# A causal-attention pipeline re-timed: the output copy ahead of the maxima, its transposes beside the first value burst, keys split a group later, the first maxima sent sooner

## The chip, the cores and the metric

The kernel runs on one core of a Trainium2 chip. The metric is the device time of one execution in microseconds (us). Before the change three runs took 2449.93, 2450.47 and 2459.86 us, median 2450.47.

## The reference

The program is a stack of eight stages over x of 8 batches, 512 tokens and 128 channels: four mixture-of-experts stages (moe) that the change leaves alone, and four attention stages. Of these one, attn0, is not causal and takes keys and values from a convolved sequence of half the length:

```python
xd = lax.conv_general_dilated(xd, conv_w, window_strides=(REDUCTION,), padding=[(1, 1)], ...)
k = xd @ k_w.T + k_b
v = xd @ v_w.T + v_b
...
att = jnp.einsum('bhnd,bhmd->bhnm', q, k) * scale
att = jax.nn.softmax(att, axis=-1)
```

The other three are causal, with 16 heads of 8 channels and 512 keys each:

```python
scores = jnp.einsum('bhqd,bhkd->bhqk', q, k)
scores = jnp.where(causal, scores, neg)
attn = jax.nn.softmax(scores, axis=-1)
ctx = jnp.einsum('bhqk,bhkd->bhqd', attn, v)
hidden = resid + (ctx @ o_w + o_b)
```

The stages run as moe0, attn0, moe0, attn1f, moe1, attn1, attn1f, moe1. attn1f normalises twice, by the layer's outer and inner norm.

## The kernel before

`attention()` (L144) does one attention stage. The work is cut into 32 groups u = 4b + g: batch b of 8, head group g of four heads. A group's scores are computed in chunks (a key block of 128 rows for one or two heads): 8 chunks in attn0, 12 in the causal stages. Softmax subtracts exact row maxima, which are found from a second set of products ("max tiles") two groups ahead: TensorE (PE) makes a max tile (L230), VectorE (DVE) reduces it (L474), PE transposes the maxima (max_T, L239), ScalarE (ACT) copies them negated (nm, L407), GpSimd (POOL) splits them into three bf16 parts (`max_split`, L556 to L562), and SyncE (SP) sends the parts as three rows into qa (`put_max`, L634), so that the score product itself subtracts them. Queries and keys are split into bf16 parts too (`split`, L531 to L537), written to scratch memory (`write_parts`, L616: six transfers for q, six for k) and loaded back by head group (`load`, L626: two for qa, two for ka).

The order of PE, ACT and DVE is written by hand: `order(u)` (L177) gives for each chunk index i "score i" of group u, "max i" of group u + 2, and then those events whose entry in the table `when` is i. The events of a group are value_p (the last key blocks of the group before), o_out (ACT copies that group's output to osb, L413), o_T (four transposes of osb, L296), ctx_T and out (projection of a batch's context, L303 and L310), max_T and nm (of group u + 1), x_T (transposes of the normalised rows of batch b + 2, L248), q, k, v (L254, L261, L266) and value0, value1 (products with the first key blocks, L284). Score chunks use a ring of three PSUM banks, max tiles another. All other products share one bank, MISC, and `take_misc()` waits until its last reader has copied it out:

```python
if name == "o_T":
    pe.wait_ge(*s.o_free.at(n + 1))
    take_misc()
```

In a plain group the last user of MISC ahead of o_T is max_T, whose reader is nm. Score 0 of a group waits for its three put_max transfers (L321), max tile 0 for the four transfers of its `load` (L225). In attn0 DVE also does the convolution (L451 to L457) between x_T and k.

POOL and SP have their own loops over u. POOL does `max_split(u+1)` first, then a spread of the values (L545), in g=2 the normalisation of batch b + 2 (L570, L572), and in g=3 both splits of batch b + 2. SP does `put_max(u+1)`, in g=0 and g=1 the loads of batch b + 1, and in g=3 both writes of batch b + 2.

Of the kernel before, what the change touches and what calls it, by code (L numbers as in the profile page):

```python
# [27 lines left out]
BF16 = mybir.dt.bfloat16  # L28
I32 = mybir.dt.int32
ALU = mybir.AluOpType  # L30
# [7 lines left out]
H, D = 16, 8  # L38
# [14 lines left out]
KMAX = ROWS  # L53
KSC = MROW + 3


# [87 lines left out]
def attention(nc, k, w, src, dst, causal, twice=False):  # L144
# [8 lines left out]
    if causal:  # L153
        chunks = ([(0, (h,), 512) for h in (0, 1, 2, 3)] + [(1, (h,), 384) for h in (0, 1, 2, 3)]
                  + [(kb, heads, S - kb * P) for kb in (2, 3) for heads in ((0, 2), (1, 3))])
        maxes = ([(3, (h,), 512) for h in (1, 0, 3, 2)] + [(2, (h,), 384) for h in (1, 0, 3, 2)]
                 + [(qb, heads, (qb + 1) * P) for qb in (1, 0) for heads in ((1, 3), (0, 2))])
        when = {"x_T": 0, "value_p": 1, "max_T": 1, "nm": 2, "q": 3, "o_out": 3, "o_T": 5, "value0": 6, "k": 7,
                "ctx_T": 7, "v": 7, "value1": 9, "out": 9}
        early, late = ((0,), (1,)), (2, 3)  # L160
    else:
        chunks = [(kb, (h,), 512) for kb in range(KB) for h in (0, 1, 2, 3)]
        maxes = [(qb, heads, nk) for qb in range(TB) for heads in ((1, 3), (0, 2))]
        when = {"x_T": 0, "value_p": 1, "max_T": 1, "nm": 2, "q": 2, "o_out": 3, "o_T": 4, "value0": 5, "k": 5,
                "ctx_T": 5, "v": 5, "out": 7}
        early, late = ((0,),), (1,)
# [10 lines left out]
    def order(u):  # L177

        b, g = u // G, u % G
        events = [("value_p", u - 1), ("o_out", u - 1), ("o_T", u - 1)] if u else []
        if u and g == 0:
            events += [("ctx_T", b - 1), ("out", b - 1)]
        if u + 1 < U:
            events += [("max_T", u + 1), ("nm", u + 1)]
# [15 lines left out]
    with nc.Block() as block:  # L202
# [166 lines left out]
        def _(act):  # L369
# [9 lines left out]
            def copy(name, n):  # L379
# [13 lines left out]
                if name == "q":  # L393
                    act.wait_ge(*s.q_full.at(n + 1))
                    if n >= 1:
                        act.wait_ge(*s.pq_ready.at(2 * n - 1))
                    nc.scalar.activation(k.q32, PS[:, MISC, :], ACT.Identity, bias=w.qb).then_inc(s.q_free.h, 1)
                if name == "k":
                    act.wait_ge(*s.k_full.at(n + 1))
                    if n >= 1:  # L400
                        act.wait_ge(*s.pq_ready.at(2 * n))
                    nc.scalar.activation(k.k32[:, 0:nk], PS[:, MISC, 0:nk], ACT.Identity, bias=w.kb).then_inc(s.k_free.h, 1)
# [33 lines left out]
        def _(dve):  # L436
# [40 lines left out]
            def tail(name, n):  # L477
# [11 lines left out]
                if name == "out":  # L489
# [7 lines left out]
            for b in range(2):  # L497
                norm(b)
                if conv and b == 0:
                    convolve(b)  # L500
                if b == 0:
                    value_rows(b)
            if conv:
# [19 lines left out]
        def _(pool):  # L523
            def split(side, b):

                full, n = (k.q32, S) if side == 0 else (k.k32[:, 0:nk], nk)
                pool.wait_ge(*(s.q_free if side == 0 else s.k_free).at(b + 1))
                if side == 0 and b >= 1:
                    pool.wait_ge(*s.parts_written.at(16 * 2 * NPROD * b))
                hi, mid, lo = (k.parts[:, side, j, 0:n] for j in range(3))  # L530
                pool.tensor_copy(hi, full).then_inc(s.sp_hi.h, 1)  # L531
                pool.wait_ge(*s.sp_hi.at(2 * b + side + 1))
                pool.tensor_tensor(k.rest[:, 0:n], full, hi, ALU.subtract).then_inc(s.sp_rest.h, 1)
                pool.wait_ge(*s.sp_rest.at(2 * b + side + 1))
                pool.tensor_copy(mid, k.rest[:, 0:n]).then_inc(s.sp_mid.h, 1)
                pool.wait_ge(*s.sp_mid.at(2 * b + side + 1))
                pool.tensor_tensor(lo, k.rest[:, 0:n], mid, ALU.subtract).then_inc(s.pq_ready.h, 1)  # L537
                pool.wait_ge(*s.pq_ready.at(2 * b + side + 1))

# [65 lines left out]


        @block.sync
        def _(sp):
            def write_parts(b):
                if b >= 1:  # L610
                    for g in range(G):
                        sp.wait_ge(*s.qk_landed[g].at(64 * b))
                for side, parts, n, scratch in ((0, Q_PARTS, S, k.q_dram), (1, K_PARTS, nk, k.k_dram)):
                    sp.wait_ge(*s.pq_ready.at(2 * b + side + 1))
                    for r, part in enumerate(parts):
                        sp.dma_start(scratch[r, :, :, 0:n].rearrange("d h t -> h d t"),  # L616
                                     k.parts[:, side, part, 0:n]).then_inc(s.parts_written.h, 16)

            def load(b, g):
                sp.wait_ge(*s.parts_written.at(16 * 2 * NPROD * (b + 1)))  # L620
                if b >= 2:
                    sp.wait_ge(*s.sc_full.at((4 * (b - 2) + g + 1) * NCH))
                for arr, scratch, n in ((k.qa, k.q_dram, S), (k.ka, k.k_dram, nk)):
                    for half in range(2):
                        heads = scratch[:, :, g * HG:(g + 1) * HG, 0:n].rearrange("r d (s f) t -> (r d) f s t", f=2)
                        sp.dma_start(arr[half * HALF:half * HALF + ROWS, b % 2, g, :, 0:n],  # L626
                                     heads[:, half, :, :]).then_inc(s.qk_landed[g].h, 16)
# [30 lines left out]
        s.oT_full: U, s.oT_free: U, s.rec_done: U, s.vs_ready: U, s.sc_full: U * NCH, s.pt_ready: U * NCH,  # L658
        s.sp_hi: 2 * B, s.sp_rest: 2 * B, s.sp_mid: 2 * B, s.pq_ready: 2 * B, s.parts_written: 16 * 2 * NPROD * B,
    }  # L660
# [394 lines left out]
class Signals:  # L1055


    def __init__(self, new):
# [18 lines left out]
        self.sp_hi, self.sp_rest, self.sp_mid = new("sp_hi"), new("sp_rest"), new("sp_mid")  # L1077
        self.pq_ready = new("pq_ready")
        self.parts_written = new("parts_written")

# [45 lines left out]
def program(nc, a, out):  # L1126
    ctx = ExitStack()
    with ctx:
        def sb(name, shape, dt=F32):
            return ctx.enter_context(nc.sbuf_tensor(name, [P] + shape, dt))  # L1130
# [29 lines left out]
        k.q32, k.k32 = sb("q32", [S])[:, :], sb("k32", [S])  # L1160
        k.rest = sb("rest", [S])
        k.parts = sb("parts", [2, 3, S], BF16)
# [28 lines left out]

        k.q_dram = nc.dram_tensor("q_parts", (NPROD, D, H, S), BF16).ap()
        k.k_dram = nc.dram_tensor("k_parts", (NPROD, D, H, S), BF16).ap()
        ROWS_Y = 2 * T
# [175 lines left out]
```

## Time and profile before

| | |
|---|---|
| median of three runs | 2450.47 us |
| profiled execution, its own time | 2460.15 us |
| its span, first to last instruction | 2458.4 us |
| PE busy | 1729.0 us, 70% |
| DVE busy | 1359.7 us, 55% |
| ACT busy | 1022.8 us, 42% |
| POOL busy | 907.4 us, 37% |
| L375, the exponentials, 1408 of them | 714.8 us |
| o_T on PE (L296): idle time ahead of it | 88.2 us |

The engines wait for each other through semaphores, so a share of busy time says little. What counts is which wait ends last in a group: a row of the timeline shows in square brackets how long its engine stood still ahead of it and who is taken to have released it. The releaser is inferred, and where an instruction waits for two things, only one is named. The clock of PE is the granted one, 1.00 for 2.4 GHz and 0.50 for 1.2 GHz.

### The profile page before, as it was taken

To read this page: it belongs to the slowest core of one execution; us is meant where nothing else is said; L and a number is where in the kernel's file an instruction comes from. 1 tells how busy PE (TensorE), PEld (TensorE's weight loads), DVE (VectorE), ACT (ScalarE), POOL (GpSimd) and SP (SyncE) were. 2 spreads that over 40 slices of the span, in tenths; PEclk is the share of its full clock that TensorE was granted. 3 is DMA by queue.
4 is the path that set the end of the run, shared out by engine and by line. 5 is a ranking of instruction groups with operands and counts; after the bars stand their busy time and mean duration, and the time that the engine had idled before them with its cause. 6 is when DMAs were issued, how large, how long until landed. Compare 5 with 4: busy or idle time off the path is not lost. (4 is left out here: it accounts for less than half of the span.)

```text
span 2458.4 us, 47327 instructions
## 1 busy us (share of the span) xinstructions
PE 1729.0 (70%) x17550; PEld 1041.4 (42%) x17552; DVE 1359.7 (55%) x2997; ACT 1022.8 (42%) x2086; POOL 907.4 (37%) x1420
## 2 busy tenths in 40 slices
PE   3426777755449898962786399999589989845873
PEld 2322232324425455542554155555345555533652
DVE  5544566655257667657111577677466766585113
ACT  1112555541116666640222056666346666611220
POOL 1223434301433544300776234432144454103772
PEclk9965799885759999975899589999779999956896
DMA  6132122201522132100332432221032223011444
GB/s 199 43 111 78 51 68 60 60 20 44 143 78 80 54 93 67 54 28 27 78 90 66 120 87 72 80 80 55 14 92 83 77 60 86 16 52 39 79 89 125
DMA packets 223566, 178.23 MB, mean 72 GB/s; under 512 B 32967, under 2 KB 211279, under 8 KB 222976
## 3 DMA queue, kind: packets, MB, share of 16 engines
q1 hardware_dynamic: 213120, 157.50, 22.4%
q0 software_dynamic: 10240, 17.96, 3.6%
q8 instruction: 133, 2.18, 0.4%
q14 instruction: 73, 0.60, 0.1%
HBM read 104.47 MB, written 72.35 MB: 72 GB/s over the span
## 5 line engine op out<-in xcount | busy, mean ns | idle before, releaser
L474 DVE TENSOR_REDUCE mx<-PS 128x2 f32<-128x512 f32 (+3 forms) x1408 | 803.0, 613 | 384.5 <-PE PS L215 287.3
L375 ACT ACTIVATE pt<-PS 128x512 f32<-128x512 f32 (+2 forms) x1408 | 714.8, 532 | 451.4 <-PE PS L215 324.8
L327 PE MATMUL PS<-qa,ka 51*128 51x512 bf16 (+3 forms) x1792 | 504.5, 323 | 40.8 <-ACT pt L375 16.3
L230 PE MATMUL PS<-ka,qa 48*128 48x256 bf16 (+3 forms) x2048 | 520.8, 314 | 11.8 <-DMA ka<-k_parts 9.5
L284 PE MATMUL PS<-pt,vs 128*32 128x512 f32 (+3 forms) x3584 | 359.6, 494 | 2.3 <-ACT pt L375 2.1
L215 PE MATMUL PS<-mask_q,identh 64*128 64x128 bf16 (+1 forms) x3072 | 360.4, 209 | 0.0
L215 PE MATMUL PS<-mask_k,identh 64*128 64x64 bf16 (+1 forms) x3072 | 346.2, 204 | 0.0
L985 POOL DMA_INDIRECT pt<-xn_rows,idx x160 | 165.6, 1035 | 424.0 <-DVE idx L919 376.3
L327 PEld LDWEIGHTS PS<-qa,ka 51*128 51x128 bf16 x1792 | 166.6, 94 | 332.3 <-ACT pt L375 196.5
L215 PEld LDWEIGHTS PS<-mask_q,identh 64*128 64x128 bf16 x3072 | 279.6, 99 | 39.3 <-issue 11.7
L215 PEld LDWEIGHTS PS<-mask_k,identh 64*128 64x128 bf16 x3072 | 271.3, 96 | 45.1 <-issue 5.3
L556 POOL CAST nm<-nm 16x128 bf16<-16x128 f32 x128 | 36.0, 281 | 645.7 <-ACT nm L407 600.1
L811 ACT ACTIVATE pt<-PS,f1b 128x512 f32<-128x512 f32 x128 | 87.9, 687 | 340.4 <-PE PS L760 337.9
L994 POOL DMA_INDIRECT y_rows<-pt,idx x160 | 159.5, 997 | 110.2 <-DVE pt L954 68.1
L230 PEld LDWEIGHTS PS<-ka,qa 48*128 48x128 bf16 x2048 | 174.6, 96 | 35.3 <-DMA ka<-k_parts 14.9
L771 PE MATMUL PS<-pt 128*128 128x128 f32 x1280 | 174.9, 301 | 8.4 <-ACT pt L811 5.3
L771 PEld LDWEIGHTS PS<-pt 128*128 128x128 f32 x1280 | 169.5, 217 | 14.5 <-issue 11.7
L946 DVE COPY pt<-PS 128x512 f32<-128x512 f32 (+1 forms) x48 | 28.9, 602 | 231.8 <-PE PS L750 231.8
L760 PE MATMUL PS<-pt 128*128 128x512 f32 (+1 forms) x384 | 155.1, 550 | 2.9 <-DVE pt L946 2.9
L296 PE MATMUL PS<-ident,osb 128*128 128x128 f32 x512 | 84.8, 289 | 88.2 <-ACT osb L413 83.8
L248 PE MATMUL PS<-ident,xa 128*128 128x128 f32 x128 | 26.3, 340 | 170.0 <-DVE xa L138 149.2
L750 PE MATMUL PS<-ident,pt 128*128 128x128 f32 x160 | 31.9, 321 | 113.7 <-DMA pt<-xn_rows,idx 113.7
(188 smaller groups left out, 2193.6 us busy)
## 6 DMA issues: line engine op xcount, KB each, us to landing
pt<-in_f_w SPq DMA_DIRECT2D x96, 256.0 KB, 3.4
q_parts<-parts SPq DMA_DIRECT2D x192, 128.0 KB, 2.4
qa<-q_parts SPq DMA_DIRECT2D x256, 96.0 KB, 2.3
k_parts<-parts SPq DMA_DIRECT2D x144, 128.0 KB, 2.4
ka<-k_parts SPq DMA_DIRECT2D x192, 96.0 KB, 2.4
pt<-y_rows SPq DMA_DIRECT2D x64, 256.0 KB, 5.3
xn_rows<-xn SPq DMA_DIRECT2D x32, 256.0 KB, 2.3
qa<-nm SPq DMA_DIRECT2D x384, 4.0 KB
```

The source lines that it names most:

```text
L215: mm = pe.matmul(PS[:, bank, col + lo:col + hi], k.identh[half * HALF:(half + 1) * HALF, j, :], table[half * HALF:(half + 1) * HALF, j, lo ...
L230: mm = pe.matmul(PS[:, bank, i * n:(i + 1) * n], k.qa[rows, b % 2, g, h // 2, qb * P:(qb + 1) * P], k.ka[rows, b % 2, g, h // 2, 0:n], sta ...
L284: mm = pe.matmul(PS[32 * h:32 * h + 32, O_BANK, q0:S], k.vs[:, g, kb, h, :], k.pt[:, u % 2, at[c] + i * n:at[c] + (i + 1) * n], start=(kb ...
L296: mm = pe.transpose(PS[:, MISC, q * P:(q + 1) * P], k.osb[:, q * P:(q + 1) * P], k.ident[:, :])
L327: mm = pe.matmul(PS[:, bank, i * n:(i + 1) * n], k.ka[rows, b % 2, g, h // 2, kb * P:(kb + 1) * P], k.qa[rows, b % 2, g, h // 2, q0:S], st ...
L375: nc.scalar.activation(k.pt[:, u % 2, at[c]:at[c] + len(heads) * n], PS[:, SC_BANK + c % RING, 0:len(heads) * n], ACT.Exp, scale=SCORE_SCA ...
L474: nc.vector.tensor_reduce(out, PS[:, MX_BANK + t % RING, 0:len(heads) * n] .rearrange("p (h n) -> p h n", n=n), AX.X, ALU.max).then_inc(s. ...
L760: pe.matmul(PS[:, H_BANK + f, 0:capacity], k.w1[:, par, f * P:(f + 1) * P], k.xeT[:, par, 0:capacity], start=True, stop=True).then_inc(s.h ...
L771: mm = pe.matmul(PS[:, Y_BANK + par, t * P:(t + 1) * P], k.hT[:, par, f, t * P:(t + 1) * P], k.w2[:, par, f, :], start=(f == 0), stop=(f = ...
L811: nc.scalar.activation(k.hT[:, par, f, 0:capacity], PS[:, H_BANK + f, 0:capacity], GELU, bias=w.b1[:, bass.ds(e * FC + f, 1)]).then_inc(s. ...
L985: pool.indirect_dma_start(k.xe[:, e % 2, t, :], None, k.xn_dram[:, :], bass.IndirectOffsetOnAxis(k.idx[:, 0, n:n + 1], 0), bounds_check=T ...
L994: pool.indirect_dma_start(k.y_rows[:, :], bass.IndirectOffsetOnAxis(k.idx[:, 1, n:n + 1], 0), k.ys[:, e % 2, t, :], None, bounds_check=2 * ...
```

## The change

Seven things are moved; no arithmetic of the result changes.

- The table `when` is new for both kinds of stage, and max_T and nm come ahead of ctx_T and out among the events of one index. ACT's order around index 3 changes, and PE does value0 directly behind o_T.
- q and k have semaphores of their own for "split" and "written", and the scratch memory is doubled (index b % 2).
- The keys of batch b + 1 (from batch 2 on) are split by POOL in g=0, behind max_split, instead of in the g=3 before, and written by SP in g=0; the queries stay in g=3.
- The loads move from g=0 and g=1 to g=1 and g=2.
- At the start of a stage POOL splits only the queries; the first keys are split by DVE (`split_first_keys`, with a buffer of its own).
- put_max(0) stands behind two loads instead of behind all loads and twelve writes.
- add_bias of the first two batches moves from POOL's start into its groups 0 and 1.

The diff, cut to its core (line numbers of the changed kernel are up to 17 higher than those of the profile):

```diff
-        when = {"x_T": 0, "value_p": 1, "max_T": 1, "nm": 2, "q": 3, "o_out": 3, "o_T": 5, "value0": 6, "k": 7,
-                "ctx_T": 7, "v": 7, "value1": 9, "out": 9}
+        when = {"value_p": 1, "max_T": 1, "o_out": 2, "nm": 3, "x_T": 3, "o_T": 5, "value0": 5, "q": 7, "ctx_T": 7,
+                "k": 9, "v": 9, "out": 9, "value1": 9}
...
-        when = {"x_T": 0, "value_p": 1, "max_T": 1, "nm": 2, "q": 2, "o_out": 3, "o_T": 4, "value0": 5, "k": 5,
-                "ctx_T": 5, "v": 5, "out": 7}
+        when = {"value_p": 1, "max_T": 1, "o_out": 2, "nm": 3, "x_T": 3, "o_T": 5, "value0": 5, "q": 6, "ctx_T": 6,
+                "k": 7, "v": 6, "out": 7}
...
+            def split_first_keys():
+
+                full, n = k.k32[:, 0:nk], nk
+                dve.wait_ge(*s.k_free.at(1))
+                hi, mid, lo = (k.parts[:, 1, j, 0:n] for j in range(3))
+                nc.vector.tensor_copy(hi, full).then_inc(s.sk_step.h, 1)
...
+                nc.vector.tensor_tensor(k.restk[:, 0:n], full, hi, ALU.subtract).then_inc(s.sk_step.h, 1)
...
+                nc.vector.tensor_copy(mid, k.restk[:, 0:n]).then_inc(s.sk_step.h, 1)
...
+                nc.vector.tensor_tensor(lo, k.restk[:, 0:n], mid, ALU.subtract).then_inc(s.kp_ready.h, 1)
...
             split(0, 0)
-            split(1, 0)
             for g in range(G):
                 spread(0, g)
             split(0, 1)
+            max_split(0)
             split(1, 1)
-            add_bias(0)
-            max_split(0)
-            add_bias(1)
             for u in range(U):
                 b, g = u // G, u % G
                 if u + 1 < U:
                     max_split(u + 1)
                 if g == 0 and b >= 1:
+                    if b + 1 < B:
+                        split(1, b + 1)
                     spread(b, 3)
+                if u < 2:
+                    add_bias(u)
...
                     split(0, b + 2)
-                    split(1, b + 2)
...
-            write_parts(0)
-            for g in range(G):
-                load(0, g)
-            write_parts(1)
+            for side in range(2):
+                write_parts(0, side)
+            load(0, 0)
+            load(0, 1)
             put_max(0)
+            load(0, 2)
+            load(0, 3)
+            write_parts(1, 0)
...
-                if g < 2 and b + 1 < B:
-                    load(b + 1, 2 * g)
-                    load(b + 1, 2 * g + 1)
+                if b + 1 < B:
+                    if g == 0:
+                        write_parts(b + 1, 1)
+                    if g in (1, 2):
+                        load(b + 1, 2 * g - 2)
+                        load(b + 1, 2 * g - 1)
                 if g == 3 and b + 2 < B:
-                    write_parts(b + 2)
+                    write_parts(b + 2, 0)
```

What it moves on ACT, in a g=3 group of attn1, before (pt is the result of an exponential, xnT the copy of x_T's transposes):

```order
L375 ACTIVATE pt<-PS 128x512
L392 ACTIVATE xnT<-PS 128x512
L375 ACTIVATE pt<-PS 128x512 x2
L407 ACTIVATE nm<-PS 16x128
L375 ACTIVATE pt<-PS 128x512
L413 ACTIVATE osb<-PS 128x512
L397 ACTIVATE q<-PS,a1qb 128x512
L375 ACTIVATE pt<-PS 128x384 x4
L402 ACTIVATE k<-PS,a1kb 128x512
```

and in the changed kernel:

```order
L376 ACTIVATE pt<-PS 128x512 x3
L414 ACTIVATE osb<-PS 128x512
L376 ACTIVATE pt<-PS 128x512
L408 ACTIVATE nm<-PS 16x128
L393 ACTIVATE xnT<-PS 128x512
L376 ACTIVATE pt<-PS 128x384 x4
L398 ACTIVATE q<-PS,a1qb 128x512
L376 ACTIVATE pt<-PS 128x512 x2
L403 ACTIVATE k<-PS,a1kb 128x512
```

nm has changed places with osb around exponential 3, and x_T's copy, q and k come later in the group.

PE in the same group, around o_T, before (mask rows are L215, scores L327, value bursts L284):

```order
L296 MATMUL PS<-ident,osb 128x128 x4
L327 MATMUL PS<-qa,ka 128x384
L215 MATMUL PS<-mask_k,identh 128x64
L215 MATMUL PS<-mask_k,identh 128x128
L230 MATMUL PS<-ka,qa 128x384
L215 MATMUL PS<-mask_q,identh 128x128
L215 MATMUL PS<-mask_q,identh 128x64
L284 MATMUL PS<-pt,vs 32x512 x4
```

and in the changed kernel:

```order
L297 MATMUL PS<-ident,osb 128x128 x4
L285 MATMUL PS<-pt,vs 32x512 x4
L328 MATMUL PS<-qa,ka 128x384
L216 MATMUL PS<-mask_k,identh 128x64
L216 MATMUL PS<-mask_k,identh 128x128
```

The value burst now follows the transposes, with no pair of score and max tile between them.

SP in one batch (here attn0), from the transfers of a g=3 on, before:

```order
L634 DMA qa<-nm 2x8x128 x6
L616 DMA q_parts<-parts 16x8x512 x6
L616 DMA k_parts<-parts 16x8x256 x6
L634 DMA qa<-nm 2x8x128 x3
L626 DMA qa<-q_parts 48x2x512 x2
L626 DMA ka<-k_parts 48x2x256 x2
L626 DMA qa<-q_parts 48x2x512 x2
L626 DMA ka<-k_parts 48x2x256 x2
```

and in the changed kernel:

```order
L633 DMA q_parts<-parts 16x8x512 x6
L651 DMA qa<-nm 2x8x128 x3
L633 DMA k_parts<-parts 16x8x256 x6
L651 DMA qa<-nm 2x8x128 x3
L643 DMA qa<-q_parts 48x2x512 x2
L643 DMA ka<-k_parts 48x2x256 x2
L643 DMA qa<-q_parts 48x2x512 x2
L643 DMA ka<-k_parts 48x2x256 x2
```

The writes of the keys stand behind the maxima sent in g=0, and the first loads behind those sent in g=1, one put further on than before.

## Rows read from the trace of the kernel before

**Rows 1.** Timeline of ACT, nm once a group, attn1f and attn1: start, duration, instruction.

```profile
777.76 0.25 ACT L407 ACTIVATE nm<-PS 16x128 f32<-16x128 f32 x1
...
999.83 0.25 ACT L407 ACTIVATE nm<-PS 16x128 f32<-16x128 f32 x1
...
1465.92 0.25 ACT L407 ACTIVATE nm<-PS 16x128 f32<-16x128 f32 x1
...
1674.84 0.25 ACT L407 ACTIVATE nm<-PS 16x128 f32<-16x128 f32 x1
```

**Rows 2.** Waits of PE in the first attn1f: us in total, times, longest.

```profile
PE PS L248 <- POOL xa L572: 10.2, 6, 1.7
PE PS L254 <- ACT nm L407: 3.6, 6, 0.6
```

**Rows 3.** Windows: length, busy PE PEld DVE ACT POOL, clock, DMA share, GB/s.

```profile
347.00:386.00 39.00, 28.79 (x227) 12.13 (x224) 27.17 (x50) 24.32 (x49) 16.65 (x34) 1.00 0.25 70
896.00:899.00 3.00, 3.00 (x28) 1.20 (x28) 0.69 (x1) 1.29 (x2) 0.95 (x1) 0.50 0.00 0
```

**Rows 4.** Timeline of ACT, a plain group of attn1.

```profile
1528.12 0.60 ACT L375 ACTIVATE pt<-PS 128x512 f32<-128x512 f32 x1 [0.62 <-PE PS L215]
1528.62 0.25 ACT L407 ACTIVATE nm<-PS 16x128 f32<-16x128 f32 x1
1528.77 0.57 ACT L375 ACTIVATE pt<-PS 128x512 f32<-128x512 f32 x1
1529.25 0.57 ACT L413 ACTIVATE osb<-PS 128x512 f32<-128x512 f32 x1
```

**Rows 5.** Timeline of PE, the same group; the last row begins the next group.

```profile
1528.21 0.19 PE L215 MATMUL PS<-mask_q,identh 64*128 64x64 bf16 x1
...
1529.87 0.66 PE L296 MATMUL PS<-ident,osb 128*128 128x128 f32 x4 [0.53 <-ACT osb L413]
1530.46 0.33 PE L327 MATMUL PS<-qa,ka 51*128 51x384 bf16 x1
...
1530.82 1.07 PE L284 MATMUL PS<-pt,vs 128*32 128x512 f32 x8
...
1534.87 0.39 PE L230 MATMUL PS<-ka,qa 48*128 48x512 bf16 x1
```

**Rows 6.** Timelines of ACT and PE in attn0: nm, and score 0 of the next group.

```profile
268.46 0.25 ACT L407 ACTIVATE nm<-PS 16x128 f32<-16x128 f32 x1
...
329.54 0.25 ACT L407 ACTIVATE nm<-PS 16x128 f32<-16x128 f32 x1
...
334.21 0.39 PE L327 MATMUL PS<-qa,ka 51*128 51x512 bf16 x1 [0.89 <-ACT pt L375]
...
349.55 0.25 ACT L407 ACTIVATE nm<-PS 16x128 f32<-16x128 f32 x1
...
385.38 0.25 ACT L407 ACTIVATE nm<-PS 16x128 f32<-16x128 f32 x1
...
466.56 0.25 ACT L407 ACTIVATE nm<-PS 16x128 f32<-16x128 f32 x1
```

**Rows 7.** Timelines of ACT, SP and PE, a g=1 group of attn1; landing time of the loads there.

```profile
1560.24 0.25 ACT L407 ACTIVATE nm<-PS 16x128 f32<-16x128 f32 x1
...
1562.20 1.92 SPq L634 DMA_DIRECT2D qa<-nm  x3
...
1565.24 0.91 SPq L626 DMA_DIRECT2D ka<-k_parts  x2
...
1567.68 0.39 PE L230 MATMUL PS<-ka,qa 48*128 48x512 bf16 x1
...
DMA to landing us min/median/max: 2.1/2.3/3.9
```

**Rows 8.** Timelines of ACT and PE, start of attn1: the first nm and the first score.

```profile
1414.20 0.27 ACT L407 ACTIVATE nm<-PS 16x128 f32<-16x128 f32 x1 [9.01 <-PE PS L239]
...
1423.43 0.60 PE L327 MATMUL PS<-qa,ka 51*128 51x512 bf16 x1 [2.63 <-DMA qa<-nm]
```

**Rows 9.** Timeline of DVE, start of attn1.

```profile
1395.15 2.47 DVE L138 TENSOR_SCALAR xa<-x,mean,rstd 128x128 f32<-128x128 f32 x4
```

More of the change, by code:

```diff
@@ L54 @@
 KSC = MROW + 3
+WRITES = NPROD
 SC_BANK = 0
@@ L182, in order @@
         events = [("value_p", u - 1), ("o_out", u - 1), ("o_T", u - 1)] if u else []
+        if u + 1 < U:
+            events += [("max_T", u + 1), ("nm", u + 1)]
         if u and g == 0:
             events += [("ctx_T", b - 1), ("out", b - 1)]
-        if u + 1 < U:
-            events += [("max_T", u + 1), ("nm", u + 1)]
         if g == 3 and b + 2 < B:
@@ L395, in copy @@
                     if n >= 1:
-                        act.wait_ge(*s.pq_ready.at(2 * n - 1))
+                        act.wait_ge(*s.qp_ready.at(n))
                     nc.scalar.activation(k.q32, PS[:, MISC, :], ACT.Identity, bias=w.qb).then_inc(s.q_free.h, 1)
@@ L400, in copy @@
                     if n >= 1:
-                        act.wait_ge(*s.pq_ready.at(2 * n))
+                        act.wait_ge(*s.kp_ready.at(n))
                     nc.scalar.activation(k.k32[:, 0:nk], PS[:, MISC, 0:nk], ACT.Identity, bias=w.kb).then_inc(s.k_free.h, 1)
@@ L494, in tail @@
                                             ALU.add).then_inc(s.res_done.h, 1)
-            statistics(nc, k, dve, src, twice)
[L497 to L502, printed above, removed]
+            def split_first_keys():
[3 more added lines that the diff above has]
+                nc.vector.tensor_copy(hi, full).then_inc(s.sk_step.h, 1)
+                dve.wait_ge(*s.sk_step.at(1))
+                nc.vector.tensor_tensor(k.restk[:, 0:n], full, hi, ALU.subtract).then_inc(s.sk_step.h, 1)
+                dve.wait_ge(*s.sk_step.at(2))
+                nc.vector.tensor_copy(mid, k.restk[:, 0:n]).then_inc(s.sk_step.h, 1)
+                dve.wait_ge(*s.sk_step.at(3))
+                nc.vector.tensor_tensor(lo, k.restk[:, 0:n], mid, ALU.subtract).then_inc(s.kp_ready.h, 1)
+            statistics(nc, k, dve, src, twice)
+            norm(0)
+            if conv:
+                convolve(0)
+            norm(1)
+            split_first_keys()
+            value_rows(0)
             if conv:
@@ L527, in split @@
                 pool.wait_ge(*(s.q_free if side == 0 else s.k_free).at(b + 1))
-                if side == 0 and b >= 1:
-                    pool.wait_ge(*s.parts_written.at(16 * 2 * NPROD * b))
+                if b >= 1:
+                    pool.wait_ge(*(s.q_written if side == 0 else s.k_written).at(16 * WRITES * b))
+                n_before = 2 * b + side - (b >= 1)
                 hi, mid, lo = (k.parts[:, side, j, 0:n] for j in range(3))
                 pool.tensor_copy(hi, full).then_inc(s.sp_hi.h, 1)
-                pool.wait_ge(*s.sp_hi.at(2 * b + side + 1))
+                pool.wait_ge(*s.sp_hi.at(n_before + 1))
                 pool.tensor_tensor(k.rest[:, 0:n], full, hi, ALU.subtract).then_inc(s.sp_rest.h, 1)
-                pool.wait_ge(*s.sp_rest.at(2 * b + side + 1))
+                pool.wait_ge(*s.sp_rest.at(n_before + 1))
                 pool.tensor_copy(mid, k.rest[:, 0:n]).then_inc(s.sp_mid.h, 1)
-                pool.wait_ge(*s.sp_mid.at(2 * b + side + 1))
-                pool.tensor_tensor(lo, k.rest[:, 0:n], mid, ALU.subtract).then_inc(s.pq_ready.h, 1)
-                pool.wait_ge(*s.pq_ready.at(2 * b + side + 1))
+                pool.wait_ge(*s.sp_mid.at(n_before + 1))
+                done = s.qp_ready if side == 0 else s.kp_ready
+                pool.tensor_tensor(lo, k.rest[:, 0:n], mid, ALU.subtract).then_inc(done.h, 1)
+                pool.wait_ge(*done.at(b + 1))
             def spread(b, g):
@@ L603, in _, with write_parts @@
                     split(0, b + 2)
-                    split(1, b + 2)
         @block.sync
         def _(sp):
-            def write_parts(b):
-                if b >= 1:
+            def write_parts(b, side):
+                parts, n, scratch = ((Q_PARTS, S, k.q_dram), (K_PARTS, nk, k.k_dram))[side]
+                ready, written = ((s.qp_ready, s.q_written), (s.kp_ready, s.k_written))[side]
+                if b >= 2:
                     for g in range(G):
[L612 to L617, printed above, removed]
+                        sp.wait_ge(*s.qk_landed[g].at(64 * (b - 1)))
+                sp.wait_ge(*ready.at(b + 1))
+                for r, part in enumerate(parts):
+                    sp.dma_start(scratch[b % 2, r, :, :, 0:n].rearrange("d h t -> h d t"),
+                                 k.parts[:, side, part, 0:n]).then_inc(written.h, 16)
             def load(b, g):
-                sp.wait_ge(*s.parts_written.at(16 * 2 * NPROD * (b + 1)))
                 if b >= 2:
                     sp.wait_ge(*s.sc_full.at((4 * (b - 2) + g + 1) * NCH))
-                for arr, scratch, n in ((k.qa, k.q_dram, S), (k.ka, k.k_dram, nk)):
+                for arr, scratch, written, n in ((k.qa, k.q_dram, s.q_written, S), (k.ka, k.k_dram, s.k_written, nk)):
+                    sp.wait_ge(*written.at(16 * WRITES * (b + 1)))
                     for half in range(2):
-                        heads = scratch[:, :, g * HG:(g + 1) * HG, 0:n].rearrange("r d (s f) t -> (r d) f s t", f=2)
+                        heads = scratch[b % 2, :, :, g * HG:(g + 1) * HG, 0:n].rearrange("r d (s f) t -> (r d) f s t", f=2)
                         sp.dma_start(arr[half * HALF:half * HALF + ROWS, b % 2, g, :, 0:n],
@@ L658, in attention @@
         s.oT_full: U, s.oT_free: U, s.rec_done: U, s.vs_ready: U, s.sc_full: U * NCH, s.pt_ready: U * NCH,
-        s.sp_hi: 2 * B, s.sp_rest: 2 * B, s.sp_mid: 2 * B, s.pq_ready: 2 * B, s.parts_written: 16 * 2 * NPROD * B,
+        s.sp_hi: 2 * B - 1, s.sp_rest: 2 * B - 1, s.sp_mid: 2 * B - 1, s.qp_ready: B, s.kp_ready: B, s.sk_step: 3,
+        s.q_written: 16 * WRITES * B, s.k_written: 16 * WRITES * B,
     }
@@ L1077, in __init__ @@
         self.sp_hi, self.sp_rest, self.sp_mid = new("sp_hi"), new("sp_rest"), new("sp_mid")
-        self.pq_ready = new("pq_ready")
-        self.parts_written = new("parts_written")
+        self.sk_step = new("sk_step")
+        self.qp_ready, self.kp_ready = new("qp_ready"), new("kp_ready")
+        self.q_written, self.k_written = new("q_written"), new("k_written")
         self.mT_full, self.mT_free = new("mT_full"), new("mT_free")
@@ L1160, in program @@
         k.q32, k.k32 = sb("q32", [S])[:, :], sb("k32", [S])
-        k.rest = sb("rest", [S])
+        k.rest, k.restk = sb("rest", [S]), sb("restk", [S])
         k.parts = sb("parts", [2, 3, S], BF16)
@@ L1190, in program @@
         k.xeT, k.w1 = part(7), part(8)
-        k.q_dram = nc.dram_tensor("q_parts", (NPROD, D, H, S), BF16).ap()
-        k.k_dram = nc.dram_tensor("k_parts", (NPROD, D, H, S), BF16).ap()
+        k.q_dram = nc.dram_tensor("q_parts", (2, NPROD, D, H, S), BF16).ap()
+        k.k_dram = nc.dram_tensor("k_parts", (2, NPROD, D, H, S), BF16).ap()
         ROWS_Y = 2 * T
```

## The prediction

> **What bounds the kernel now.** I read the batch lengths first, then one group on TensorE (PE) and ScalarE (ACT), then the rows around each moved step. A batch is four groups, and the row in which ACT stores negated maxima (nm, L407) comes once a group, so twenty groups lie between the two rows of a pair. In the causal stage attn1 this gives (1674.84 − 1465.92) / 5 = 41.78 us for a batch, in attn1f (999.83 − 777.76) / 5 = 44.41 [rows 1]. The 2.63 us that attn1f is longer lie at x_T: there PE waits 1.7 us for normalised rows from GpSimd (POOL), 10.2 us in 6 times [rows 2], and behind such a wait stands a stretch at a granted clock of 0.50 [rows 3].
>
> In a plain causal group PE is the bound. Its one hole to speak of is the 0.53 us in which o_T waits until 1529.87 for ACT [rows 4, 5]. In attn0 the bound is another: POOL splits the negated maxima, SP sends them, and the next group's score 0 waits for them. nm ends at 329.54 + 0.25 = 329.79, and score 0 starts at 334.21, 4.42 us later [rows 6]. (The row names the exponential as releaser; ACT's was long done, so the wait is for the maxima.) One attn0 batch at clock 1.00 took 385.38 − 349.55 = 35.83 us, and the mean of five is (466.56 − 268.46) / 5 = 39.62, so some 3.8 us a batch go with a lower clock [rows 3, 6].
>
> **nm moved behind the output copy.** Before, ACT does exponential 2, nm, exponential 3, osb; after, exponential 2, osb, exponential 3, nm. It is the same work, from 1528.12 to 1529.82 [rows 4]. o_T needs osb, but it also needs bank MISC, which the reading of max_T by nm frees. So o_T still starts at 1529.87 and the 0.53 us stay: worth 0, not −0.53. nm's end goes from 1528.62 + 0.25 = 1528.87 to 1529.82, 0.95 us later in every group. What follows from that shows in three places.
>
> *Plain causal groups.* From nm's new end to the next group's start at 1534.87 there are 5.05 us [rows 5], and by attn0's loop the maxima need 4.42. Cost 0, with 0.6 us of cover left.
>
> *Loads of the next batch.* The load of its first head group moves from g=0 to g=1, on SP's queue behind that group's put_max, and the first max tile of g=2 needs it. In the g=1 shown, nm ends at 1560.24 + 0.25 = 1560.49, the three puts issue from 1562.20, and the load's second k transfer issues at about 1565.7 (the second of the two from 1565.24, 0.91 us together). Landing takes 2.3 us at the median, so 1568.0: 7.5 us after nm. The puts took 1.92 us here, which I hold to be long; I take 7.3. From nm to the first max tile of g=2 there are 1567.68 − 1560.49 = 7.19 us, and with nm 0.95 later 6.24 [rows 7]. The new stall is 7.3 − 6.24 = 1.1 us in 7 batches of 3 causal stages: **+23**. Bounds: 0.85 to 1.5 each, +18 to +32.
>
> *attn0.* Its plain group is nm's end plus 4.42, so each of the four groups grows by 0.95, +3.8 a batch; at full clock a batch becomes 39.6, and the convolution, q and k of g=3 coming later add some 0.3 (an estimate): 39.9. How much lower clock remains can't be read; between nothing and the present 3.8 I take three quarters, since longer waits leave PE no busier: 42.8. That is 3.2 over 39.62: +16 in five steady batches, and by the same loop +6 in the other three. **+22**, bounds +5 (all at full clock) and +33.
>
> **x_T from place 0 to 3, in g=3.** Place 3's pair ends at 1528.21 + 0.19 = 1528.40 [rows 5]; x_T needs MISC after nm, at 1529.87, so PE stands 1.47 us. ACT's copy of x_T then holds o_T for some 0.2. In exchange the 0.53 us at o_T and the 0.6 us of q's wait for nm [rows 2] go: +0.5 in 18 batches of three stages, **+9**. In attn1f x_T comes 3.9 us later in the group than the place where it waited 1.7 for POOL, so that wait goes, and with it the clock loss behind it: of the 2.63 us I count 2.5 in 6 batches of 2 stages, **−30**. Bounds: the wait alone, 1.7 × 12 = −20, and all, −32.
>
> **Value burst directly behind o_T.** Before, one score pair stood between them, 1530.82 − 1530.46 = 0.36 us [rows 5]. The pair still has to run; what goes is one change between the paired and the full form. No row isolates it; between 0 and 0.36 I take 0.09, near the lower end because the pair stays, in 17 groups of 3 stages (g=0 and 2, and the last batch's g=1, where nothing else waits): **−5** (0 to −18).
>
> **Start of a stage.** put_max(0) had twelve writes ahead of it; nm(0) ends at 1414.47 in attn1 and score 0 starts at 1423.43, 8.96 us on [rows 8]. After, it stands ahead of two of the four loads, and the load behind it binds, at 7.3 as above. That gives 1.7 here, and the same reading 3.4 in attn0 and 1.2 in each attn1f; since the first loads wait for the queries alone before the keys, some 2.5 more over the four: **−10** (−5 to −13). VectorE (DVE) does the first key split while POOL does the queries'. add_bias moves into the first groups, where POOL idles. The later keys cost POOL the same four instructions a group on, and SP the same six transfers behind another put_max: 0, covered as long as k is written before g=1's load; adding nm's end (3.9), POOL's two splits (1.6 and about 4) and the six writes with their landing (about 6) inside the 10.8 us of g=0, the load in g=1 comes some 3 us later than that.
>
> **New drops of the clock.** Two new holes of over 1 us appear in a causal batch. attn1f's 1.7 us hole cost more than itself, 2.63 us a batch [rows 1, 2]; mine are shorter: **+3** (0 to +24).
>
> **Sum**: 23 + 22 + 9 − 30 − 5 − 10 + 3 = +12. The profiled execution took 2460.15 us around its span of 2458.4, 9.7 over the median 2450.47 of the runs shown; on it the sum is 2472. On the median: **2463 us**. A measurement of this kernel tells about 0.5% from no change, 12 us: 2438.2 and 2462.7. The forecast lies at that edge.
>
> **A page against a row.** At attn1's start four DVE normalisations of 128x128 took 2.47 us together, while POOL split keys [rows 9]. The Trainium skill, "SBUF — State Buffer", section "Who interferes with whom", says that a VectorE instruction with two SBUF inputs contends with a GpSimd instruction that reads SBUF, and a copy or cast in a two-port mode shuts GpSimd out for its whole length. By that rule the DVE key split and POOL's query split would take turns; the trace agrees as far as that row goes, and what would follow is rival D.
>
> **Rivals.**
> A, *the clock holds*: attn0 runs at full clock (+5, not +22) and the causal holes cost nothing more (0, not +3). 12 − 17 − 3 = −8: **2443**, no change. For it, one attn0 batch did run at 1.00 [rows 3]; against, the mean of the others is 3.8 or more longer. 0.22.
> B, *the clock falls at the new holes*: of 39 (21 at the loads, 18 at x_T) some 16 are followed by a stretch at 0.50 that loses 1.5 us, +24: **2487**, slower. For it, what stands behind attn1f's hole [rows 3]; against, mine are shorter. It decides if these holes are followed by 0.50 as that one was. 0.13.
> C, *the o_T hole goes*: were osb alone what o_T waits for, it would start 0.53 earlier in 17 groups of 3 stages, −27: **2436**, faster. For it, the row names osb as releaser; against, MISC is free no sooner than nm ends. The same time comes out if the loads land within 6.2 us of nm. 0.10.
> D, *DVE and POOL shut each other out* at the start: up to 1.2 us a stage on the query split, which halves the −10: **2468**, slower. 0.05.
> That the change does less than it says is excluded: each engine's order shows the moves.
>
> **How the numbers follow.** Forecast 0.50. Of it about 0.32 lie above 2462.7, with B and D 0.50 slower; A and the rest make 0.38 the same; most of C with a little of A 0.12 faster. The range, 2440 to 2488, reaches from below A to B's middle; C and half of B lie outside, under 0.2 in all.
>
> **What would show it.** After: o_T in plain groups still starts about 0.5 us late, now behind nm; the first max tile of g=2 waits about 1.1 us for a transfer of qa or ka; x_T in g=3 waits 1.5 us for nm and never for POOL; from score 0 to score 0 plain attn0 groups are 0.95 us longer; from nm(0) to score 0 it is about 7 us. It would be wrong if the loads land within 6.2 us of nm (23 less), if o_T starts before nm's end, or if attn0's batch stays under 41 us.

## The result and the profile after

The changed kernel is slower by 1.7%. Ten runs of it took 2485.48 to 2505.18 us, median 2496.42, against 2442.99 to 2465.50, median 2454.13, for ten of the kernel before: ratio 1.0166, 95% interval 1.0141 to 1.0191, or 35 to 47 us more. The forecast was +12 us, with 2488 us as its upper bound. The profiled execution has a span of 2486.8 us against 2458.4.

The time of a stage can be read from the timeline of ACT, from the end of its first nm to the end of its last exponential. Of the 28.4 us between the spans the four attention stages give +38.5; the rest, the moe stages and the time ahead of each first nm, was 10 us shorter in this execution. This table also holds the experiments to come. "Half" counts the g=3 groups of the three causal stages, of 18 with an x_T, in which a stretch at a granted clock of 0.50 begins.

| kernel | attn0 | attn1f | attn1 | attn1f | half | ratio to before |
|---|---|---|---|---|---|---|
| before | 315.1 | 347.8 | 334.2 | 349.0 | 7 | 1 |
| changed | 337.8 | 348.7 | 351.7 | 346.4 | 7 | 1.0166 (1.0141 to 1.0191) |
| e11 changed again | 339.7 | 347.6 | 353.6 | 349.3 | 7 | one run |
| e1 load first | 322.2 | 341.0 | 337.4 | 340.0 | 9 | 0.9955 (0.9936 to 0.9973) |
| e2 nm at 2 | 308.9 | 332.8 | 332.1 | 330.9 | 0 | 0.9843 (0.9823 to 0.9864) |
| e3 old order | 322.0 | 349.3 | 335.4 | 348.2 | 3 | 0.9986 (0.9964 to 1.0009) |
| e4 table only | 355.8 | 347.3 | 349.2 | 346.6 | 10 | 1.0224 (1.0202 to 1.0246) |
| e5 fill at the load | 337.9 | 355.7 | 348.5 | 348.1 | 9 | 1.0142 (1.0119 to 1.0164) |
| e6 both | 285.9 | 328.8 | 326.1 | 327.7 | 0 | 0.9646 (0.9622 to 0.9671) |
| e7 copy at 2 | 289.3 | 317.3 | 314.2 | 315.2 | 0 | 0.9547 (0.9527 to 0.9567) |
| e8 start only | 315.9 | 355.2 | 341.3 | 353.1 | 7 | 1.0062 (1.0037 to 1.0087) |
| e9 x_T at 2 | 283.3 | 336.5 | 331.7 | 338.3 | 3 | 0.9725 (0.9687 to 0.9762) |
| e10 fill at x_T | 314.7 | 335.4 | 333.3 | 334.5 | 0 | 0.9872 (0.9834 to 0.9909) |
| e12 mixed | 281.7 | 317.5 | 314.9 | 315.6 | 0 | 0.9509 (0.9486 to 0.9532) |

The timeline of PE in attn1 of the changed kernel shows the three holes, in brackets at the right: o_T in a plain group, the first max tile of g=2, and x_T in g=3.

```profile
1497.10 0.63 PE L297 MATMUL PS<-ident,osb 128*128 128x128 f32 x4 [0.62 <-ACT nm L408]
...
1504.24 0.39 PE L231 MATMUL PS<-ka,qa 48*128 48x512 bf16 x1 [0.72 <-DMA ka<-k_parts]
...
1515.45 0.19 PE L216 MATMUL PS<-mask_q,identh 64*128 64x64 bf16 x1
...
1517.21 0.63 PE L249 MATMUL PS<-ident,xa 128*128 128x128 f32 x4 [1.56 <-ACT nm L408]
```

o_T waits about as long as before, 0.62 us against 0.53 [rows 5], now for nm by name. x_T stands 1.56 us from the end of place 3's pair. ACT in the same group:

```profile
1515.37 0.60 ACT L376 ACTIVATE pt<-PS 128x512 f32<-128x512 f32 x1 [0.62 <-PE PS L216]
1515.86 0.59 ACT L414 ACTIVATE osb<-PS 128x512 f32<-128x512 f32 x1
1516.34 0.60 ACT L376 ACTIVATE pt<-PS 128x512 f32<-128x512 f32 x1
1516.81 0.25 ACT L408 ACTIVATE nm<-PS 16x128 f32<-16x128 f32 x1
1517.87 0.60 ACT L393 ACTIVATE xnT<-PS 128x512 f32<-128x512 f32 x1 [0.81 <-PE PS L249]
```

The four from exponential 2 on end with nm now, 1.69 us after it began, where they ended with osb in 1.70 [rows 4]. SP ahead of the max tile at 1504.24 sends the maxima first, then the load:

```profile
1498.66 1.68 SPq L651 DMA_DIRECT2D qa<-nm  x3
1500.46 0.81 SPq L643 DMA_DIRECT2D qa<-q_parts  x2
1501.31 0.90 SPq L643 DMA_DIRECT2D ka<-k_parts  x2
```

The waits of PE over attn1 (total, times, longest):

```profile
PE PS L297 <- ACT nm L408: 14.7, 24, 0.8
PE PS L249 <- ACT nm L408: 9.4, 6, 1.6
PE PS L231 <- DMA ka<-k_parts: 9.3, 8, 1.8
```

and over attn0:

```profile
PE PS L328 <- DMA qa<-nm: 32.8, 22, 2.3
PE PS L231 <- DMA ka<-k_parts: 17.4, 7, 3.4
```

In attn0 the score waits for the maxima by name, and the first max tile of g=2 waits 2.5 us a batch for its load on top of it.

What the waits don't show is the clock. Two windows of attn1, each behind an x_T hole of 1.56 us (columns as in [rows 3]):

```profile
1607.20:1610.50 3.30, 3.20 (x20) 1.06 (x16) 1.50 (x4) 0.89 (x3) 0.64 (x2) 0.50 0.02 4
1695.90:1699.20 3.30, 3.29 (x19) 1.09 (x14) 1.57 (x4) 1.04 (x3) 0.70 (x3) 0.50 0.04 9
```

From exponential to exponential, g=3 took 12.54 us in attn1 without such a stretch and 13.9 with one.

### The profile page after: what moved, and what is told of

Same layout as the page of the kernel before. It is cut to its first block and busy times, and to the rows that moved or that the text cites. A ratio compares the mean times of both kernels' runs of the same rounds, so it can differ in the third digit from the quotient of the medians.

```text
span 2486.8 us, 47391 instructions
## 1 busy us (share of the span) xinstructions
PE 1731.7 (70%) x17550; PEld 1040.2 (42%) x17552; DVE 1363.0 (55%) x3013; ACT 1005.2 (40%) x2086; POOL 894.6 (36%) x1404
## 5 line engine op out<-in xcount | busy, mean ns | idle before, releaser
L475 DVE TENSOR_REDUCE mx<-PS 128x2 f32<-128x512 f32 (+3 forms) x1408 | 792.0, 613 | 431.6 <-PE PS L216 309.6
L376 ACT ACTIVATE pt<-PS 128x512 f32<-128x512 f32 (+2 forms) x1408 | 701.3, 536 | 522.0 <-PE PS L216 363.4
L231 PE MATMUL PS<-ka,qa 48*128 48x256 bf16 (+3 forms) x2048 | 511.3, 315 | 57.0 <-DMA ka<-k_parts 54.6
L546 POOL CAST parts<-q 128x512 bf16<-128x512 f32 x32 | 19.5, 610 | 277.2 <-ACT q L398 272.5
```

The lines of the kernel that those rows point to most:

```text
L231: mm = pe.matmul(PS[:, bank, i * n:(i + 1) * n], k.qa[rows, b % 2, g, h // 2, qb * P:(qb + 1) * P], k.ka[rows, b % 2, g, h // 2, 0:n], sta ...
L376: nc.scalar.activation(k.pt[:, u % 2, at[c]:at[c] + len(heads) * n], PS[:, SC_BANK + c % RING, 0:len(heads) * n], ACT.Exp, scale=SCORE_SCA ...
L475: nc.vector.tensor_reduce(out, PS[:, MX_BANK + t % RING, 0:len(heads) * n] .rearrange("p (h n) -> p h n", n=n), AX.X, ALU.max).then_inc(s. ...
```

## The experiments

Times are compared by their ratio to the kernel before, run on the same chip. "Holes theory" is: the cost lies in the waits seen above and in the half clock behind them. The rivals are that the clock falls by itself, and that the cost sits in the new splits and queues ("plumbing").

**e1_load_first.** The first load ahead of put_max in g=1.

```diff
+                if g == 1 and b + 1 < B:
+                    load(b + 1, 0)
                 if u + 1 < U:
                     put_max(u + 1)
...
-                    if g in (1, 2):
-                        load(b + 1, 2 * g - 2)
-                        load(b + 1, 2 * g - 1)
+                    if g == 1:
+                        load(b + 1, 1)
+                    if g == 2:
+                        load(b + 1, 2)
+                        load(b + 1, 3)
```

> The changed kernel with one edit: in g=1 SP loads head group 0 of the next batch ahead of put_max. Holes theory (the time lies in the wait of g=2's first max tile, 21 times about 1.05 us in the causal stages and some 17 us in attn0, and in the half clock behind these holes): 35 to 55 us under the changed kernel, about the time of the kernel before; plain g=2 groups of attn1 at 8.9 us, and fewer stretches at 0.50 in attn1 (4 now, 1 to 2 then). Rival 'the clock falls by itself': the holes go (about 39 us) but attn1 keeps its 4 stretches. Rival 'plumbing' (the key split in the next group, the extra writes): under 10 us gained.

Measured 0.9955, 2.1% or 52 us under the changed kernel. g=2 takes 8.92 us in every batch, and attn0's stage falls by 15.7 us. So moving the load alone on SP's queue takes back more than the whole loss. attn1 keeps three stretches at 0.50, all behind x_T; the expectation had overlooked that this hole stays.

**e2_nm_at_2.** The old order of nm and osb in the new tables.

```diff
-        when = {"value_p": 1, "max_T": 1, "o_out": 2, "nm": 3, "x_T": 3, ...
+        when = {"value_p": 1, "max_T": 1, "nm": 2, "o_out": 3, "x_T": 3, ...
```

> The changed kernel with nm back at index 2 and o_out back at 3, in both tables. Holes theory: nm ends 0.95 us sooner in every group, so the hole in g=2 shrinks from 1.05 to about 0.1 (20 us in the causal stages), x_T's from 1.56 to about 0.6 (17 us), attn0's loop by 0.95 a group (20 to 30 us); o_T waits about as long, now for osb: 50 to 65 us under the changed kernel, some 10 to 20 below the kernel before. Rival 'plumbing': within 10 us of the changed kernel.

Measured 0.9843, 79 us under the changed kernel and 39 under the one before, more than the 50 to 65 expected. o_T waits 0.53 us for osb again, x_T 0.6 for nm, and not one of 18 g=3 groups has a stretch at 0.50. What nm's delay cost is thus larger than the sum of the waits that the expectation added up.

**e3_old_order.** Both tables as before, the rest as changed.

> The changed kernel with both old tables; the new splits, writes, loads and start stay. Holes theory: all that the start gained (about 8 us) against a remainder of 0.1 us at g=2's loads and the old POOL wait of attn1f: 0 to 10 us below the kernel before, about 2447. Rival 'plumbing': the 42 us stay, about 2490.

Measured 0.9986, inside what was expected: the plumbing alone neither costs nor brings anything that can be told.

**e4_table_only.** The reverse: the kernel before with the two new tables.

> The kernel before with the two new tables alone; splits, writes, loads and start as before. Holes theory: no wait at g=2 (8.92 us in the causal stages), x_T's 1.56 us hole in every g=3 with stretches at 0.50 behind about half of them, attn0's loop 0.95 longer, and no gain at the start: about what load_first shows plus 5 us, between 0.6% under the kernel before and 0.2% over it. Rival 'the table itself costs the time': 1 to 2% over the kernel before.

Measured 1.0224: the expectation missed, and the time lies just above its rival's 1 to 2%. The table alone is worse than the whole change. g=2 takes 8.92, as expected, but g=0 takes 11.4 to 12.6 us in the causal stages where it took 10.75, and 13.8 to 15.0 in attn0, where it took 9.0 to 11.7. SP's timeline in a g=0 of attn1:

```profile
1507.56 3.80 SPq L616 DMA_DIRECT2D q_parts<-parts  x6
1511.40 4.83 SPq L616 DMA_DIRECT2D k_parts<-parts  x6
1516.28 1.68 SPq L634 DMA_DIRECT2D qa<-nm  x3
```

and PE behind it:

```profile
1519.10 0.39 PE L327 MATMUL PS<-qa,ka 51*128 51x512 bf16 x1 [1.51 <-DMA qa<-nm]
```

The table makes q and k later, so their twelve writes run into the next group, and its maxima leave only behind the last of them. Splitting the keys a group later is what keeps put_max free of this; it then needs the loads a group later, and these stood behind another put_max.

**e5_fill.** Four products more ahead of the wait of g=2's first max tile in the causal stages, into a bank that the tile overwrites.

```diff
+                    if causal and g == 0 and b >= 1:
+                        for _ in range(FILL):
+                            pe.matmul(PS[:, bank, 0:n], k.qa[rows, (b - 1) % 2, 2, 0, 0:P],
+                                      k.ka[rows, (b - 1) % 2, 2, 0, 0:n], start=True, stop=True)
+                    pe.wait_ge(*s.qk_landed[g].at(64 * (b + 1)))
```

> The changed kernel with four products more ahead of the wait of g=2's first max tile in the causal stages; they write a bank that the max tile overwrites, and keep PE busy for about 0.9 of the hole's 1.05 us. Holes theory, clock part: g=2 stays at about 10.05 us, but no stretch at 0.50 follows it any more; 5 to 12 us under the changed kernel. Rival 'the clock falls by itself': no difference over 3 us, or slower by what the products outlast the hole.

Measured 1.0142, not told from the changed kernel. The wait in attn1 fell from 9.3 to 2.0 us and no stretch at 0.50 is left in its g=2 (two before), but the first attn1f has three there, and 9 stand behind x_T. This one settles nothing about the load's hole.

**e10_fill_x.** The same in x_T's hole, on e1: six products, into the bank of the next max tile.

```diff
+            def fill(u):
+
+                pe.wait_ge(*s.max_taken.at(before(u + 2, 4, NMX)))
+                for _ in range(6):
+                    pe.matmul(PS[:, MX_BANK + 4 % RING, 0:512], k.qa[HALF:HALF + KMAX, (u // G) % 2, u % G, 0, 0:P],
+                              k.ka[HALF:HALF + KMAX, (u // G) % 2, u % G, 0, 0:512], start=True, stop=True)
...
+                        if causal and name == "x_T":
+                            fill(u)
                         project(name, n)
```

> load_first (9 of 18 g=3 groups of the causal stages with a stretch at 0.50) with six products more in x_T's hole; they write a bank that the next max tile overwrites and fill about 1.3 of the 1.56 us. Holes theory, clock part: the stretches in g=3 fall to 0 to 3 of 18, g=3 stays at 12.5 to 12.8 us, 8 to 13 us under load_first, ratio to the kernel before about 0.991. Rival 'the clock falls by itself': 7 to 11 stretches stay, time within 3 us of load_first.

Measured 0.9872 against 0.9955. x_T comes no sooner (g=3 12.55 and 12.73 us, as e1's undisturbed ones), but all nine stretches are gone and the three causal stages take 1003.2 us instead of 1018.4, 15.1 less where 8 to 13 were expected. Windows over attn1's steady part, e1 first:

```profile
1430.00:1740.00 310.00, 281.84 (x4114) 166.29 (x4112) 217.25 (x424) 198.80 (x440) 117.66 (x223) 0.98 0.26 72
```

and e10:

```profile
1410.00:1725.00 315.00, 293.83 (x4271) 172.61 (x4264) 218.92 (x428) 204.45 (x453) 120.87 (x230) 1.00 0.25 71
```

Nothing but work in the hole was added, so it was PE's standing there that brought the half clock. (attn0 was 7.5 us shorter too, where nothing was edited, at 86 us of half clock where e1 had 97; so the 0.8% between the two ratios is more than the fill is worth.)

**e6_both.** The edits of e1 and e2.

> Both edits, nm at 2 and the first load ahead of put_max. Holes theory: the two waits add up, and what is left at g=2 with nm at 2 (0.1 to 1.2 us in the causal stages, 16 us over attn0) goes: 15 to 30 us under nm_at_2 alone, ratio to the kernel before about 0.975. Rival: the two remove the same wait, so nothing over 5 us is left to gain.

Measured 0.9646, 2.0% or 48 us under e2, more than the 15 to 30 expected. By the stages of the two profiles, 45 us apart, 23 us of it lie in attn0, where e2 still waited 16.0 us for the load, and 13 in the causal stages; the other 9 lie outside these spans.

**e9_xT_at_2.** e6 with x_T one place sooner in the causal stages, which gives a hole between 0.6 and 1.56.

```diff
-        when = {"value_p": 1, "max_T": 1, "nm": 2, "o_out": 3, "x_T": 3, ...
+        when = {"value_p": 1, "max_T": 1, "nm": 2, "x_T": 2, "o_out": 3, ...
```

> The kernel of both edits with x_T at index 2 instead of 3 in the causal stages: nm ends no later, but PE stands about 1.0 us instead of 0.6 ahead of x_T, since one pair less lies ahead of it. Holes theory, clock part: if the half-clock stretches at 4 to 5 us of g=3 come from x_T's hole, a hole of 1.0 brings some of them back, between none and 9 of 18 at 1.4 us each; time 0 to 12 us over the kernel of both edits. Rival 'it was the late nm, not the hole': no stretch, and the time within 4 us of it.

Measured 0.9725, 0.8% or 19 us over e6, more than the 12 expected at most. x_T's hole is 0.9 us (5.5 in 6 waits of attn1), and 3 of 18 groups have a stretch at 0.50. g=3 itself is 0.9 us longer, not 0.3, which makes 16 of the 24 us that the causal stages grew. The rest of the 0.9 stands at o_T in the same group, 2.3 to 2.5 us behind x_T: its hole grew by 0.55 us, from 0.37 to 0.92 in attn1f and from 0.19 to 0.74 in attn1. So e9 has two larger holes in a group, not one, and all three stretches lie in attn1f, where both are 0.92.

**e7_copy_at_2.** e6 with ACT in the order exponential 2, nm, osb, exponential 3.

```diff
-        when = {"value_p": 1, "max_T": 1, "nm": 2, "o_out": 3, "x_T": 3, ...
+        when = {"value_p": 1, "max_T": 1, "nm": 2, "o_out": 2, "x_T": 3, ...
...
-        events = [("value_p", u - 1), ("o_out", u - 1), ("o_T", u - 1)] if u else []
+        events = [("value_p", u - 1)] if u else []
         if u + 1 < U:
             events += [("max_T", u + 1), ("nm", u + 1)]
+        if u:
+            events += [("o_out", u - 1), ("o_T", u - 1)]
```

> The kernel of both edits, with ACT in the order exponential 2, nm, osb, exponential 3: osb ends 0.48 us sooner and nm no later. Holes theory: o_T's 0.53 us hole goes in some 17 groups of each causal stage, 20 to 30 us under the kernel of both edits. Rival 'the copy is not what o_T waits for': no difference over 3 us; second rival, score 6 then waits for exponential 3: part of the gain, under 10 us.

Measured 0.9547, 24 us under e6: plain groups fall from 8.85 to 8.38 us. This removes the hole that the change only renamed.

**e8_start_only.** The kernel before with put_max(0) ahead of two loads and max_split(0) ahead of the next batch's splits.

```diff
-            for g in range(G):
-                load(0, g)
-            write_parts(1)
+            load(0, 0)
+            load(0, 1)
             put_max(0)
+            load(0, 2)
+            load(0, 3)
+            write_parts(1)
```

> The kernel before with the start alone re-ordered: put_max(0) ahead of the loads of head groups 2 and 3 and of the next batch's writes, max_split(0) ahead of that batch's splits. Theory: from nm(0) to the first score it is 5 to 7 us where it was 9.2 to 10.7, but the max tiles of group 2 then wait for their load, so that from nm(0) to the second group only 1 to 3 us a stage are left: 4 to 10 us under the kernel before in all, 0.2 to 0.4%. Rival (what was forecast): 10 us or more.

Measured 1.0062, slower: a miss of sign. The first score comes sooner, 6.95 us after nm(0) to its exponential where it was 9.76 in attn1, but now the twelve writes stand ahead of put_max(1):

```profile
1432.46 3.83 SPq L616 DMA_DIRECT2D q_parts<-parts  x6
1436.33 5.21 SPq L616 DMA_DIRECT2D k_parts<-parts  x6
1441.58 1.68 SPq L634 DMA_DIRECT2D qa<-nm  x3
```

and the second group's score 0 waits for it:

```profile
1444.39 0.60 PE L327 MATMUL PS<-qa,ka 51*128 51x512 bf16 x1 [4.18 <-DMA qa<-nm]
```

The first group took 15.0 us where it took 8.45.

**e11_after_again.** The changed kernel unedited, for a second profile.

> The changed kernel once more, for a second profile of it: by the holes theory again 8.9 us groups of g=2 lengthened to about 10.05, x_T holes of 1.56 us in 18 groups and a stretch at 0.50 behind 5 to 11 of them; attn0 about 338 us from its first nm to its last exponential.

As expected in each: 7 stretches behind x_T, g=2 mostly at 10.0 to 10.7 us, attn0 339.7. Three stretches lie in g=2 of attn1, behind the load's hole, where one group takes 14.81 us.

**e12_mixed.** e7 in the causal stages, e6's order in attn0.

> The kernel of copy_at_2 in the causal stages, with nm at 2 and o_out at 3 in attn0, as in the kernel of both edits. Holes theory: attn0 is bound by the loop of the maxima, so the sooner copy gains nothing there; its stage took 289.3 us with copy_at_2 and 285.9 and 283.3 with the other order, at 53, 39 and 28 us of half clock: 0 to 6 us under copy_at_2, ratio to the kernel before about 0.953. Rival: no difference that can be told.

Measured 0.9509 (0.9486 to 0.9532) against 0.9547 (0.9527 to 0.9567), the lowest here, though the two intervals overlap: 2336.0 us where the kernel before took 2456.8. Its attn0 is 7.6 us shorter than e7's, at 28 us of half clock where e7 had 53.

## Why the prediction was wrong

Each wait that it named is there; the sum of their sizes was too small. The step that failed most is the last of them, new drops of the clock, +3 where the profiles show about +15. A second one, attn0, has the right size by luck and the wrong parts.

| step | forecast | measured in the profiles |
|---|---|---|
| o_T behind the output copy | 0 | 0 in the causal stages: waits 0.62 us for nm, 0.53 for osb before |
| loads of the next batch | +23 | +23: waits of 7.0, 9.3 and 6.8 us in the causal stages |
| attn0 | +22 | +25: stage +22.7, with 2.7 gained at its start; made of other parts, see below |
| x_T, with POOL's wait gone | +9 − 30 | about −18 without the clock: 12.54 for 11.90 us in attn1, 12.73 for a mean of 14.57 in attn1f |
| value burst behind o_T | −5 | −4: 0.05 us in g=0, 0.15 in g=1 |
| start of a stage | −10 | −5, from nm(0) to the second group's first exponential |
| new drops of the clock | +3 | about +15 |

The right column adds up to +36; the attention stages of this profile give +38.5 and the ten runs 35 to 47. Of the 24 us between +12 and +36 the clock makes 12, the start 5, attn0 and x_T 3 each.

**New drops of the clock.** "mine are shorter: +3 (0 to +24)" took the hole at x_T, put at 1.47 us and measured at 1.56, as too short to matter. 7 of 18 such groups were followed by 0.50, each 1.2 to 1.4 us longer, 9 us in all, and two of the load's holes in attn1 for 6 more. The trace of before had such a count to read: behind the 1.7 us holes of its two attn1f a stretch at 0.50 began in 7 of 12 groups, which took 15.0 us and more where the other five took 13.7. e10 shows the cause for x_T, since filling that hole removed every stretch; the table shows 0 of 18 at 0.6 us in each of e2, e6, e7 and e12, 3 of 18 at 0.9 in e9 (with a second hole), and 7 to 10 of 18 at 1.56 in five profiles. Rival B had the mechanism and was given 0.13; its price was too high, 16 stretches and +24 where there were 9 and about +15, and its 2487 us still lies under the measured 2496. For the load's hole e5 leaves open how much is clock, and how much a load that lands late.

**Start of a stage.** The forecast looked at put_max(0) alone. Score 0 does come 6.14 us after nm(0) in the causal stages, sooner than the 7.3 that it took. (Its 3.4 for attn0 counts to the exponential, 10.73 us; to score 0 it is 10.09, which makes 2.8.) But in the changed kernel q's six writes stay behind it and ahead of put_max(1), and the max tiles of group 2 wait for their load, so the first group takes 9.5 to 11.4 us in the causal stages where it took 8.0 to 8.9. e8 shows the same in the large.

**attn0.** A batch took 42.0 us in the mean of batches 1 to 5, where 42.8 was forecast and 39.6 measured before, but not by the loop that the forecast described. That loop was to make each group 0.95 us longer. From exponential to exponential and at a clock of 1.00, g=0 took 9.77 us where it took 8.97, g=1 8.48 where it took 8.04, and g=2, read in e1 without the load's stall, 8.42 where it took 7.77. On top came the load's stall, which the forecast counted in the causal stages alone: 17.4 us of waiting, and e1 gets 15.7 us of stage time back. A gain came too that it had no term for, as it had looked at o_T's wait in attn1 only. In attn0 PE waited for it, before and then changed:

```profile
PE PS L296 <- ACT osb L413: 40.7, 31, 1.6
PE PS L297 <- ACT nm L408: 14.2, 23, 0.8
```

By the stage times of one profile each (e1 and e10, which are the same there, differ by 7.5 us), the exchange of nm and osb cost 36.3 us in attn0 (e6 to e1), the load's place 15.7 (e1 to changed), and the rest of the change had gained 29.2 (before to e6). That these add up to near +22 is luck.

**Rivals A, C and D.** A is out: attn0 had more half clock, not less, 109 us of its stage where it was 92. C is out: neither did o_T start before nm's end nor did the loads land within 6.2 us of it (in the group shown it was 7.3 from nm's end at 1496.95 to the max tile at 1504.24). D's effect exists, the other way round. The timelines of POOL and DVE at the start of attn1, POOL first:

```profile
1408.64 1.15 POOL L553 TENSOR_TENSOR parts<-rest,parts 128x512 bf16<-128x512 f32 x1
```

```profile
1408.87 1.21 DVE L502 CAST parts<-k 128x512 bf16<-128x512 f32 x1 [5.28 <-ACT k L403]
1410.11 0.69 DVE L504 TENSOR_TENSOR restk<-k,parts 128x512 f32<-128x512 f32 x1
1410.84 0.43 DVE L506 CAST parts<-restk 128x512 bf16<-128x512 f32 x1
```

DVE's first cast begins inside POOL's instruction and takes 1.21 us, until 0.29 us after that one's end; the second, with POOL idle, takes 0.43. POOL's 1.15 us are what it needs alone. The Trainium skill, "SBUF — State Buffer", section "Who interferes with whom", says that whichever engine issues first holds the shared ports for its whole instruction. The trace agrees in who waited: here POOL was first, so the key split lost 0.8 us and the query split nothing. It bears out the reading of [rows 9] too: the four normalisations of 2.47 us took 1.11 at the start of attn1 in the changed kernel, where POOL stood idle.

**What the change could have been.** The new splits cost nothing that can be told by themselves (e3), and with them the load can stand ahead of put_max and nm stay early. By the ratios this is worth 3.5% (e6, 87 us); the exchange of nm and osb then costs 3.1% (e6 to e1, 76 us) and the load's place 2.1% (e1 to changed, 52 us). The forecast's gains, 30 + 5 + 10, and its costs, 23 + 22 + 9 + 3, were both too small; that the errors cancel in part is luck. With osb directly behind nm in the causal stages this is e12, 4.9% under the kernel before. The early transposes, doubled scratch and later key split were together worth having (e6); the exchange of nm and osb and one place in SP's queue turned them into a loss.

## What to carry to other kernels

Before moving a transfer, list what stands ahead of it on its queue and what it will stand ahead of: here one load behind one put cost more than the whole loss (e1), and a put moved forward left its writes ahead of the next put (e8). Where two results must both be there, delaying the one with the longer chain behind it gains nothing at the wait and costs along that chain. Price a hole on the busiest engine by its length and by the clock behind it, and test the second part by filling the hole with work that nobody needs (e10).

## What was not expected of the hardware

A hole of 1.56 us on PE, at a granted clock of 1.00 until then, was followed by a stretch at 0.50 in 7 to 10 of 18 cases, which made the group 1.1 to 1.6 us longer over five profiles, and holes of 0.6 us in none of 72. Products that nobody reads, put into the hole, removed all nine stretches and took 15.1 us off three stages (e1 to e10). A cast of DVE beside a POOL instruction took 1.21 us instead of 0.43.
